# Attention stage: the order of context, query, look-up and scores, and the comparison one unit ahead

## The chip, the core and the metric

The program runs on one core of one Trainium2 chip. The metric is the device time of one execution in microseconds (us). Before the change it is 2713.99 us, the median of 3 runs (2712.55 to 2718.63). The core has five engines that run side by side, each taking its own instructions strictly in order and waiting on semaphores for the others: PE (TensorE, matmuls and transposes through the matrix array), DVE (VectorE), ACT (ScalarE), POOL (GpSimd) and SP (SyncE, which here only issues DMAs).

## What is computed

The model has two layers on x (4 sequences of 512 tokens, 512 wide). Layer 0 is a latent cross-attention with 16 heads followed by a feed-forward net whose weights are given as indices into a table of 16 values. Layer 1 is a sparse learned adjacency (top 153 of 512 affinities in a row, taken from the context) and a mixture of 64 experts. The part that the change touches is the first, cut to what matters:

```python
q_hk  = layernorm(x) @ Wq.T                       # per head: 512 -> 128
q_big = rope(q_hk @ w_kc_q)                       # per head: 128 -> 384
scores = (q_big @ W_qr) . (kv_r @ W_kr)           # per head: 512 x 512
attn  = softmax(scores)
out  += (attn @ kv_r) @ w_kc_kv @ Wo              # added over the 16 heads
w     = lut[idx]                                  # ghost_linear: weights looked up by index
thr   = top_k(sim, 153)[-1]                       # adjacency: threshold of each row
```

The look-up of the feed-forward weights and the top-k of the adjacency have nothing to do with the attention; the kernel does them in the background of the attention stage, a sixty-fourth of the first and a sixty-fourth of the second beside each piece of attention.

## The kernel before, in words

The kernel has four stages one after the other: preparation, attention (`phase_attention`, from about 115 us to 1575 us of the profile), feed-forward and mixing, experts. Only attention is changed. It is cut into 64 units: head h (16 of them) times sequence b (4 of them), unit number u = 4h + b. Each engine has its own loop over heads, written as `body(0)`, a hardware loop over heads 1 to 14, and `body(15)`; within a body the four units are unrolled. The order of the instructions on each engine is written out by hand, and the engines meet at counting semaphores (`need` and `wait_ge` wait until a semaphore has reached a count).

What PE does in unit u, in this order (line numbers of the profile):

- `turn` (L736): transposes the four 128x512 tiles of the softmax weights of unit u-1 into the banks `ps_t`; ACT copies each into `attnT` (`evac_back`, L596).
- `query` (L715): the product of the rotated query `qrot` with the folded weights `w1`, three full-precision matmuls into the bank `ps_q`. The third waits for `c_add` on POOL (L514), the addition behind the last piece of the rotation (`rope_c`, DVE, L833).
- `context` (L754): softmax weights times values of unit u-1; it waits for the fourth copy of `evac_back`.
- `scores` (L119 to L123) for the tiles 0 and 1. They need the query cut into a high part (ACT copies it, `evac_qp`, L580) and a low part (DVE subtracts, `low_part`, L899).
- `look_up` (L747): 33 short matmuls of `onehot` with the table, into the banks `ps_r`. `onehot` is made on DVE by `spread` (L889), a comparison of the replicated indices `idxr` with 16 values. `onehot` is one buffer: `spread` waits at L888 until the look-up that read it last is done.
- `q_heads` (L681) of unit u+1; `scores` 2; then `output` tiles of u-1, `latent` pieces of u+1 (the rotation's input) and `scores` 3, interleaved.

What DVE does in unit u: `spread`, then some steps of the top-k (`background`; `SHARES` at L440 says which of the 41 steps of a head go to which of the three places of a unit), `low_part` of the query, more top-k, `maxes` of the scores 0 and 1 (L839), more top-k, `low_part` of the next unit's q_heads result, and then the remaining maxima, the additions of the output and the rotation `rope_ab`, `rope_c` of unit u+1.

What ACT does: `evac_back` of u-1, `evac_qp`, `evac_ctx` of u-1, the exponentials 0 and 1, `evac_lut`, `evac_q` of u+1, the exponentials 2 and 3.

SP issues the loads. `replicate` (L467) fetches the indices of one unit in eight broadcast DMAs into the single buffer `idxr`, and waits until the comparison that read it last is done. In `weights(h)` the order is: `wq`, `wc`, `replicate(h,0)`, `w1`, `w2`, the next head's indices, the affinities `aff` (needed by the first top-k step of the head), `replicate` of b = 1, 2, 3.

Of the kernel before, what the change touches and what calls it, by code (L numbers as in the profile page):

```python
# [55 lines left out]
ROUNDS = (TOP - 1) // 8  # L56
# [329 lines left out]
def phase_attention(nc, a, x_sb, xT, kvT, kv, ident, g):  # L386

    with ExitStack() as stack:
# [48 lines left out]
        TOPK_OPS = 2 * ROUNDS + 2  # L437


        SHARES = ((0, 6), (6, 10), (10, 11)), ((11, 15), (15, 19), (19, 21)), \  # L440
                 ((21, 25), (25, 29), (29, 31)), ((31, 35), (35, 39), (39, 2 * ROUNDS + 3))

        def loop(eng, body):

# [5 lines left out]
        @block.sync  # L450
        def _(sp):
            def load(dst, src, h, what):
                sp.dma_start(dst, src[bass.ds(h, 1), :, :].rearrange("o p n -> p (o n)"))\
                    .then_inc(s[what], 16)

            wq_f = wq[:, :, :].rearrange("p k n -> p (k n)")

            def replicate(h, b):
                u = h * 4 + b
                need(sp, s["onehot_made"], u)  # L460
                stand(sp)
                if b == 0:
                    need(sp, s["idx_out"], h * 16)
                stand(sp)
                for r in range(SAME):
                    row = a["idxh"][bass.ds(h, 1), b * SAME + r, :]
                    sp.dma_start(idxr[r * LUT:(r + 1) * LUT, :], row.broadcast_to([LUT, BLOCKS * P]))\  # L467
                        .then_inc(s["idx_rep"], 16)

            def weights(h):  # L470

                need(sp, s["q_full"], h * 4)
                load(wq_f, a["wq"], h, "wq_in")
                need(sp, s["w2_hi"], h)
                need(sp, s["w2_lo"], h)
                load(part_raw[:, :], a["wc"], h, "wc_in")
                if isinstance(h, int) and h == 0:
                    sp.dma_start(rot[:, :, :], a["rot"]).then_inc(s["rot_in"], 16)
                replicate(h, 0)
                need(sp, s["qp_full"], h * 4)  # L480
                load(w1[:, :], a["w1"], h, "w1_in")
                sp.wait_ge(s["wc_hi"], h + 1)
                sp.wait_ge(s["wc_lo"], h + 1)
                stand(sp)
                load(part_raw[:, :], a["w2"], h, "w2_in")

                if not (isinstance(h, int) and h == HEADS - 1):
                    need(sp, s["idx_cast"], h)
                    stand(sp)
                    load(idx[:, :], a["idx"], h + 1, "idx_in")  # L490
                need(sp, s["kept_made"], h)
                need(sp, s["tanh_done"], h)
                load(aff[:, :], a["aff"], h, "aff_in")
                for b in range(1, BATCH):
                    replicate(h, b)

            def body(h):
                weights(h)

            loop(sp, body)  # L500
# [71 lines left out]
        def _(act):  # L572
# [5 lines left out]
            def evac_qp(u):  # L578
                act.wait_ge(s["qp_full"], u + 1)
                act.activation(qp[:, 0, :], ps_q[:, :], ACT.Copy).then_inc(s["qp_evac"], 1)  # L580
# [19 lines left out]
            def evac_ctx(u):  # L600
                act.wait_ge(s["ctx_full"], u + 1)
                need(act, s["o_full"], u * 4)
                act.activation(ctx_raw[:, :], ps_t[1][:, :], ACT.Copy).then_inc(s["ctx_evac"], 1)
                act.activation(ctx[:, 0, :], ps_t[1][:, :], ACT.Copy).then_inc(s["ctx_evac"], 1)  # L604
# [33 lines left out]
            def body(h):  # L638
                for b in range(BATCH):
                    u = h * 4 + b  # L640
                    first = isinstance(h, int) and u == 0
                    last = isinstance(h, int) and u == UNITS - 1
                    if b == 1:
                        high_part(w2, part_raw, "w2", h, "o_full", h * 16)
                    if b == 3 and not last:
                        high_part(wc, part_raw, "wc", h + 1, "cc_full", h * 8 + 8)
                    if not first:
                        evac_back(u - 1)
                    evac_qp(u)
                    if not first:  # L650
                        evac_ctx(u - 1)
                    exps(u, b, (0, 1))
                    evac_lut(u)
                    if not last:
                        evac_q(u + 1)
                    exps(u, b, (2, 3))
                    if b == 1:
                        act.wait_ge(s["aff_in"], h * 16 + 16)
                        need(act, s["kept_made"], h)
                        act.activation(tanh[:, :], aff[:, :], ACT.Tanh, scale=0.5 * AFF_SCALE)\  # L660
                            .then_inc(s["tanh_done"], 1)
                    if b == 1 and not (isinstance(h, int) and h == HEADS - 1):
                        store_indices(h)
                    if b == 3:
                        store(h)
# [8 lines left out]
        def _(pe):  # L674
# [100 lines left out]
            def body(h):  # L775
                for b in range(BATCH):
                    u = h * 4 + b
                    first = isinstance(h, int) and u == 0
                    last = isinstance(h, int) and u == UNITS - 1
                    pb, ph = (b - 1) % 4, h if b else h - 1  # L780
                    nb, nh = (b + 1) % 4, h if b < 3 else h + 1
                    if not first:
                        for j in range(SEQ_T):
                            turn(u - 1, pb, j)
                    query(u, b, h)
                    if not first:
                        context(u - 1, pb)
                    scores(u, b, 0)
                    scores(u, b, 1)
                    look_up(h, b)  # L790
                    if not last:
                        q_heads(u + 1, nb, nh)
                    scores(u, b, 2)
                    if not first:
                        output(u - 1, pb, ph, 0)
                    if not last:
                        latent(u + 1, nb, nh, 0)
                    scores(u, b, 3)
                    if not first:
                        output(u - 1, pb, ph, 1)  # L800
                        output(u - 1, pb, ph, 2)
                    if not last:
                        latent(u + 1, nb, nh, 1, (0,))
                    if not first:
                        output(u - 1, pb, ph, 3)
                    if not last:
                        latent(u + 1, nb, nh, 1, (1,))
# [9 lines left out]
        def _(dve):  # L817
# [63 lines left out]
                    dve.scalar_tensor_tensor(kept[:, :], tanh[:, :], 1.0, left[:, :], ALU.add, ALU.mult)\  # L881
                        .then_inc(s["kept_made"], 1)

            def spread(h, b):

                u = h * 4 + b
                dve.wait_ge(s["idx_rep"], (u + 1) * 16 * SAME)
                need(dve, s["lut_full"], u)  # L888
                dve.tensor_scalar(onehot[:, :], idxr[:, :], g["which"][:, 0:1], None, ALU.is_equal)\  # L889
                    .then_inc(s["onehot_made"], 1)  # L890

            def background(h, share):
                for n in range(*share):
                    topk(h, n)
# [4 lines left out]
                dve.tensor_tensor(pair[:, 1, :], ps[:, :], pair[:, 0, :], ALU.subtract).then_inc(s[name + "_lo"], 1)  # L899

            low_part(qT, ps_q, "q", 0)
            dve.wait_ge(s["rot_in"], 16)
            rope_ab(0, 0)
            rope_ab(0, 1)
# [2 lines left out]
            def body(h):  # L907
                for b in range(BATCH):
                    u = h * 4 + b
                    first = isinstance(h, int) and u == 0  # L910
                    last = isinstance(h, int) and u == UNITS - 1
                    spread(h, b)
                    background(h, SHARES[b][0])
                    low_part(qp, ps_q, "qp", u)
                    background(h, SHARES[b][1])
                    maxes(u, b, (0, 1))
                    background(h, SHARES[b][2])
                    if not last:
                        low_part(qT, ps_q, "q", u + 1)
                    maxes(u, b, (2,))  # L920
                    if not first:
                        add_out(u - 1, (b - 1) % 4, (0,))
                    if not last:
                        rope_ab(u + 1, 0)
                    maxes(u, b, (3,))
                    if not last:
                        rope_ab(u + 1, 1)
                    sums(u, b)
                    if not first:
                        add_out(u - 1, (b - 1) % 4, (1, 2, 3))  # L930
                    if not last:
                        rope_c(u + 1)
# [956 lines left out]
```

## Time and profile before

The profiled execution took 2711.74 us itself; its span from the first to the last instruction is 2708.4 us.

| what | value |
|---|---|
| median of 3 runs | 2713.99 us |
| profiled execution, span | 2711.74 us, 2708.4 us |
| PE busy | 2464.6 us (91%) |
| DVE busy | 2023.0 us (75%) |
| POOL busy | 1178.2 us (44%) |
| ACT busy | 1146.8 us (42%) |
| mean granted clock of PE | 0.965 of full speed |
| PE busy from 1000 to 1400 us, inside attention | 373.98 us of 400 |

How to read it: busy time is averaged over four stages with different limits, so it says that PE is the engine to look at, and no more. What a change in attention is worth has to be read inside attention, in the gaps of PE: which wait ends them, and how often.

### The profile page before, as it was taken

What the parts mean: (1) busy time and instruction counts of PE and PEld (TensorE: products, weight loads), DVE (VectorE), ACT (ScalarE), POOL (GpSimd) and SP (SyncE); (2) the same over time, 40 slices, a digit from 0 to 9 for tenths busy, and PEclk for the clock granted to TensorE, in tenths of its full rate; (3) what the DMA queues carried; (4) which work ended last, traced back from release to release, by engine and by line L of the source; (5) the groups of instructions that cost most, each with busy time, mean ns of one, the idle gap of its engine ahead of it and who ended that gap; (6) DMA issues with size and microseconds to landing.
All of it is one profiled execution on the core that took longest, in us unless ns stands there. A gap on an engine that the chain in (4) does not pass through costs nothing. (4 is left out here: it accounts for less than half of the span.)

```text
span 2708.4 us, 45426 instructions
## 1 busy us (share of the span) xinstructions
PE 2464.6 (91%) x14424; PEld 1828.8 (68%) x14424; DVE 2023.0 (75%) x3428; ACT 1146.8 (42%) x2091; POOL 1178.2 (44%) x1001
## 2 busy tenths in 40 slices
PE   3799999999999999999999989999965999999997
PEld 1456556555555555565556668877855999999997
DVE  4288788888888888888888834566567888888885
ACT  2433333333333333333333433333313666666664
POOL 0133333333333333333333334433514777777774
PEclk7899999999999999999999999999987999999999
DMA  8734443444344434443445240101106999999996
GB/s 259 229 64 89 82 92 62 81 85 92 62 81 85 92 62 81 84 92 62 81 85 88 38 173 0 47 0 46 47 32 221 265 270 268 267 267 270 268 267 120
DMA packets 151958, 335.61 MB, mean 124 GB/s; under 512 B 42640, under 2 KB 62480, under 8 KB 143120
## 3 DMA queue, kind: packets, MB, share of 16 engines
q1 hardware_dynamic: 81056, 242.82, 37.4%
q0 software_dynamic: 28672, 67.13, 11.4%
q10 hardware_dynamic: 42096, 24.25, 3.1%
q14 instruction: 94, 0.77, 0.1%
q8 instruction: 40, 0.66, 0.1%
HBM read 262.41 MB, written 71.70 MB: 123 GB/s over the span
## 5 line engine op out<-in xcount | busy, mean ns | idle before, releaser
L587 ACT ACTIVATE attn<-ps_s,nmax 128x512 f32<-128x512 f32 x256 | 174.9, 685 | 313.1 <-DVE nmax L839 313.1
L509 POOL TENSOR_TENSOR qrot<-prod 128x512 f32<-128x512 f32 x128 | 162.2, 1289 | 326.7 <-DVE prod L823 326.7
L1566 POOL DMA_INDIRECT out<-y_e,rows x128 | 227.1, 1775 | 91.7 <-DMA out<-y_e,rows 37.2
L681 PE MATMUL ps_q<-xT,wq 128*128 128x512 f32 x512 | 247.3, 628 | 9.2 <-DMA wq<-in_wq 9.2
L869 DVE MAX8 top<-left 128x8 f32<-128x512 f32 x304 | 210.9, 694 | 28.0
L754 PE MATMUL ps_t<-attnT,kv 128*128 128x512 f32 x512 | 230.3, 592 | 0.8 <-ACT attnT L596 0.8
L715 PE MATMUL ps_q<-qrot,w 128*128 128x512 f32 x384 | 190.6, 610 | 43.7 <-POOL qrot L514 41.9
L546 POOL TENSOR_TENSOR ctx<-ctx_raw,ctx 128x512 fp32r<-128x512 f32 x64 | 81.5, 1273 | 323.9 <-ACT ctx L604 323.9
L899 DVE TENSOR_TENSOR qT<-ps_q,qT 128x512 fp32r<-128x512 f32 x64 | 44.3, 691 | 209.9 <-ACT qT L576 209.9
L119 PE MATMUL ps_s<-kvT,qp 128*128 128x512 f32 x256 | 151.0, 590 | 49.5 <-DVE qp L899 49.0
L871 DVE MATCH_REPLACE8 left<-top,left 128x512 f32<-128x512 f32 x288 | 194.6, 676 | 0.0
L754 PEld LDWEIGHTS ps_t<-attnT,kv 128*128 128x128 f32 x512 | 97.2, 190 | 123.0 <-issue 122.0
L1555 POOL DMA_INDIRECT xg<-via_xn,rows x128 | 141.1, 1102 | 87.2 <-PE ps_xg L1609 47.4
L681 PEld LDWEIGHTS ps_q<-xT,wq 128*128 128x128 f32 x512 | 96.8, 200 | 108.0 <-issue 98.5
L839 DVE TENSOR_REDUCE nmax<-ps_s 128x1 f32<-128x512 f32 x256 | 168.5, 679 | 0.2
L514 POOL TENSOR_TENSOR qrot<-prod 128x512 f32<-128x512 f32 x64 | 131.3, 2052 | 80.0 <-DVE prod L833 80.0
L823 DVE TENSOR_TENSOR prod<-ps_r,rot 128x512 f32<-128x512 f32 x256 | 163.5, 680 | 0.7 <-PE ps_r L123 0.7
L596 ACT ACTIVATE attnT<-ps_t 128x512 f32<-128x512 f32 x256 | 133.5, 598 | 66.7 <-PE ps_t L736 66.6
L715 PEld LDWEIGHTS ps_q<-qrot,w 128*128 128x128 f32 x384 | 62.8, 189 | 125.5 <-POOL qrot L514 92.2
L1237 POOL TENSOR_TENSOR dn<-ld,dn 128x512 fp32r<-128x512 f32 x44 | 59.8, 1359 | 200.1 <-ACT dn L1170 200.1
L119 PE MATMUL ps_tgu<-xgT,cut_g 128*128 128x256 f32 x512 | 145.4, 284 | 1.4 <-ACT xgT L1664 1.4
L123 PE MATMUL ps_tgu<-xgT,cut_g 128*128 128x256 f32 x512 | 145.2, 284 | 0.3 <-DVE xgT L1743 0.3
(233 smaller groups left out, 7215.7 us busy)
## 6 DMA issues: line engine op xcount, KB each, us to landing
idxr<-via_idxh SPq DMA_DIRECT2D x512, 132.0 KB, 5.2
raw_g<-in_w_gate SPq DMA_DIRECT2D x64, 512.0 KB, 6.2
raw_u<-in_w_up SPq DMA_DIRECT2D x64, 512.0 KB, 7.8
raw_d<-in_w_down SPq DMA_DIRECT2D x64, 512.0 KB, 5.6
idx<-in_idx SPq DMA_DIRECT2D x16, 528.0 KB, 7.7
via_lutgu<-w_gu ACTq DMA_DIRECT2D x16, 352.0 KB, 3.1
fold<-in_woT ACTq DMA_DIRECT2D x4, 1024.0 KB, 21.0
x_sb<-in_x SPq DMA_DIRECT2D x4, 1024.0 KB, 19.3
```

Source lines behind the costliest of these rows:

```text
L119: pe.matmul(out, a_hi, b_hi, start=start, stop=False)
L123: return pe.matmul(out, a_hi, b_lo, start=False, stop=stop)
L509: pool.tensor_tensor(qrot[:, t, :], prod[:, 2 * t, :], prod[:, 2 * t + 1, :], ALU.add)\
L587: act.activation(attn[:, b % 2, j, :], ps_s[j % 2][:, :], ACT.Exp, bias=nmax[:, b % 2, j:j + 1], accum_out=esum[:, b % 2, j:j + 1]).then_i ...
L681: mm = pe.matmul(ps_q[:, :], wq[:, k, :], xT[:, k, b * SEQ:(b + 1) * SEQ], start=(k == 0), stop=(k == KT - 1))
L715: mm = pe.matmul(ps_q[:, :], w1[:, t * P:(t + 1) * P], qrot[:, t, :], start=(t == 0), stop=(t == QT - 1))
L754: mm = pe.matmul(ps_t[1][:, :], kv[:, b * SEQ_T + l, :], attnT[:, l, :], start=(l == 0), stop=(l == SEQ_T - 1))
L823: ins = dve.tensor_tensor(prod[:, t, :], ps_r[r][:, :], rot[:, tab, :], ALU.mult)
L839: dve.tensor_reduce(nmax[:, b % 2, j:j + 1], ps_s[j % 2][:, :], AX, ALU.max, negate=True)\
L869: dve.max(top8[:, :], src[:, :]).then_inc(s["topk"], 1)
L871: dve.match_replace(left[:, :], top8[:, :], src[:, :], LOWEST).then_inc(s["topk"], 1)
L1566: pool.indirect_dma_start(a["acc"][:, :], bass.IndirectOffsetOnAxis(ap=rows[:, qq, n:n + 1], axis=0), y[:, qq % 2, n, :], None, compute_op ...
```

## The change

The program's semaphores, buffers and instructions stay the same in number; their order changes on four engines.

- PE: `context` of u-1 goes ahead of `query` of u, and `look_up` goes from behind the scores 0 and 1 to a place directly behind `query`. The output tiles stay where they were.
- ACT follows: `evac_ctx` ahead of `evac_qp`, and `evac_lut` ahead of the exponentials.
- DVE: the comparison `spread` makes the one-hot tile of the next unit instead of this one. It stands behind the first share of the top-k and ahead of `low_part` of the query. Unit 0's comparison is made before the loop, ahead of the first rotation. The shares of the top-k become 6, 1 and 3 steps in a unit (4 in the last) instead of 6, 4 and 1 or 4, 4 and 2.
- SP: `replicate(h, 1)` goes ahead of `w2`, the next indices and `aff`, behind `w1`.

```diff
-        SHARES = ((0, 6), (6, 10), (10, 11)), ((11, 15), (15, 19), (19, 21)), \
-                 ((21, 25), (25, 29), (29, 31)), ((31, 35), (35, 39), (39, 2 * ROUNDS + 3))
+        SHARES = ((0, 6), (6, 7), (7, 10)), ((10, 16), (16, 17), (17, 20)), \
+                 ((20, 26), (26, 27), (27, 30)), ((30, 36), (36, 37), (37, 2 * ROUNDS + 3))
...
                 load(w1[:, :], a["w1"], h, "w1_in")
+                replicate(h, 1)
                 sp.wait_ge(s["wc_hi"], h + 1)
...
-                for b in range(1, BATCH):
+                for b in range(2, BATCH):
                     replicate(h, b)
...
                     if not first:
                         evac_back(u - 1)
-                    evac_qp(u)
                     if not first:
                         evac_ctx(u - 1)
+                    evac_qp(u)
+                    evac_lut(u)
                     exps(u, b, (0, 1))
-                    evac_lut(u)
...
-                    query(u, b, h)
                     if not first:
                         context(u - 1, pb)
+                    query(u, b, h)
+                    look_up(h, b)
                     scores(u, b, 0)
                     scores(u, b, 1)
-                    look_up(h, b)
...
-            def spread(h, b):
-
-                u = h * 4 + b
+            def spread(u):
+
                 dve.wait_ge(s["idx_rep"], (u + 1) * 16 * SAME)
                 need(dve, s["lut_full"], u)
...
             low_part(qT, ps_q, "q", 0)
+            spread(0)
             dve.wait_ge(s["rot_in"], 16)
             rope_ab(0, 0)
...
-                    spread(h, b)
                     background(h, SHARES[b][0])
+                    if not last:
+                        spread(u + 1)
                     low_part(qp, ps_q, "qp", u)
```

## Rows read from the trace of the kernel before

**Rows 1.** Busy time by stretch, two units: us, engines, PEclk, DMA share, GB/s

```profile
940.03:965.60 25.57, 22.20 (x109) 14.03 (x108) 19.46 (x35) 8.78 (x20) 7.57 (x8) 0.93 0.31 43
965.60:987.23 21.63, 20.74 (x110) 13.27 (x109) 18.14 (x34) 8.70 (x20) 8.82 (x8) 1.00 0.38 63
```

**Rows 2.** Waits of PE, 160 to 1560 us: total us, times, longest

```profile
PE ps_s L119 <- DVE qp L899: 43.7, 13, 3.4
PE ps_q L715 <- POOL qrot L514: 41.9, 49, 0.9
```

**Rows 3.** Timeline of PE, one unit: start, us, engine, line, idle before

```profile
985.38 2.01 PE L736 MATMUL ps_t<-ident,attn 128*128 128x128 f32 x16
987.23 1.88 PE L715 MATMUL ps_q<-qrot,w 128*128 128x512 f32 x4
...
990.96 3.60 PE L754 MATMUL ps_t<-attnT,kv 128*128 128x512 f32 x8
...
995.79 0.99 PE L747 MATMUL ps_r<-g_lutm,onehot 128*128 128x24 bf16 x33
996.63 3.68 PE L681 MATMUL ps_q<-xT,wq 128*128 128x512 f32 x8
```

**Rows 4.** Timeline of DVE, the same unit

```profile
986.32 1.28 DVE L833 TENSOR_TENSOR prod<-ps_r,rot 128x512 f32<-128x512 f32 x2
987.51 1.31 DVE L889 TENSOR_SCALAR onehot<-idxr,g_which 128x4224 bf16<-128x4224 bf16 x1
988.74 0.08 DVE L871 MATCH_VALUE_LOAD left<-top,left 128x8 f32 x1
...
991.85 0.67 DVE L899 TENSOR_TENSOR qp<-ps_q,qp 128x512 fp32r<-128x512 f32 x1
```

**Rows 5.** Timeline of ACT, the same unit

```profile
986.02 2.11 ACT L596 ACTIVATE attnT<-ps_t 128x512 f32<-128x512 f32 x4 [1.52 <-PE ps_t L736]
991.16 0.60 ACT L580 ACTIVATE qp<-ps_q 128x512 fp32r<-128x512 f32 x1 [3.03 <-PE ps_q L715]
```

**Rows 6.** Timeline of POOL: c_add without and with a comparison beside it

```profile
940.50 1.26 POOL L514 TENSOR_TENSOR qrot<-prod 128x512 f32<-128x512 f32 x1 [1.30 <-DVE prod L833]
...
987.67 2.27 POOL L514 TENSOR_TENSOR qrot<-prod 128x512 f32<-128x512 f32 x1 [1.30 <-DVE prod L833]
```

**Rows 7.** Timeline of DVE and of PE, a head's first unit

```profile
942.05 1.82 DVE L889 TENSOR_SCALAR onehot<-idxr,g_which 128x4224 bf16<-128x4224 bf16 x1 [1.64 <-issue]
...
948.93 0.68 DVE L899 TENSOR_TENSOR qp<-ps_q,qp 128x512 fp32r<-128x512 f32 x1
...
949.74 0.79 PE L119 MATMUL ps_s<-kvT,qp 128*128 128x512 f32 x1 [3.37 <-DVE qp L899]
```

**Rows 8.** Busy time by stretch: PEclk (third from the end) behind two gaps

```profile
950.00:951.00 1.00, 1.00 (x3) 0.81 (x4) 0.90 (x3) 0.00 (x0) 0.00 (x0) 0.50 0.92 118
...
1571.40:1572.00 0.60, 0.58 (x3) 0.49 (x4) 0.00 (x0) 0.00 (x0) 0.00 (x0) 1.00 0.00 0
```

**Rows 9.** Timeline of PE behind the last unit

```profile
1565.20 3.70 PE L754 MATMUL ps_t<-attnT,kv 128*128 128x512 f32 x8 [0.79 <-ACT attnT L596]
...
1571.42 0.50 PE L119 MATMUL ps_t<-w,ctx 128*128 128x512 f32 x1 [2.52 <-POOL ctx L546]
```

**Rows 10.** Start of attention: timelines of SP, DVE, PE; landing of aff

```profile
115.97 4.44 SPq L467 DMA_DIRECT2D idxr<-via_idxh  x8
...
121.87 0.43 SPq L453 DMA_DIRECT2D affin<-via_aff  x1
...
131.00 1.86 DVE L889 TENSOR_SCALAR onehot<-idxr,g_which 128x4224 bf16<-128x4224 bf16 x1 [0.72 <-DMA idxr<-via_idxh]
133.98 0.69 DVE L869 MAX8 top<-affin 128x8 f32<-128x512 f32 x1 [1.12 <-DMA affin<-via_aff]
...
139.49 0.80 PE L119 MATMUL ps_s<-kvT,qp 128*128 128x512 f32 x1 [5.35 <-DVE qp L899]
...
DMA to landing us min/median/max: 3.1/4.5/12.0
```

## The prediction, made before the run

> **What bounds the kernel now.** I read the page first: PE is busy for 91% of the span and no other engine comes near, so the gaps of PE are what a change of order can fill or widen. Then the busy time by stretch, unit by unit [rows 1]: an ordinary unit of attention lasts 21.63 us and holds 20.74 us of PE work, DVE is busy for 18.14 us of it; the first unit of a head lasts 25.57 us. Three of the four units of a head are like the first kind (21.56, 21.63 and 21.69 us), so PE bounds attention and waits only about 0.9 us in such a unit. Then the waits of PE [rows 2] say where: 49 times 0.85 us in `query` for `c_add` on POOL, and 13 times 3.37 us ahead of the scores for the query's low part on DVE. The second kind is the first unit of a head [rows 7]: behind the jump of the loop DVE starts 1.64 us late, makes the comparison, does six top-k steps, and only then subtracts. It has a price beyond the gap: behind it the granted clock is 0.50, the lower of PE's two levels (1.2 instead of 2.4 GHz) [rows 8], and the same matmuls take 22.20 instead of 20.74 us [rows 1], 1.46 us more. In all, what the change could win back in attention is 41.9 + 43.7 + 13 x 1.46 = 104.6 us.
>
> **The change part by part.** I walk through an ordinary unit in the new order and write T for the start of its transposes.
>
> *The old waits go.* `query` is now behind `context`, some 3.6 us later [rows 3]. `c_add` takes 1.26 us without a comparison beside it and 2.27 us with one [rows 6]; it starts about 2.3 us behind T (987.67 against 985.38 [rows 3, 6]), so that it ends 4.6 us behind T at the latest, and the third part of `query` comes some 8 us behind T (2.8 us to the start of `context`, below, 3.6 for it and 1.9 for the first two parts [rows 3]). The 41.9 us go entirely. The 3.37 us go in the form they had, with the clock loss.
>
> *A wait ahead of `context`.* Until now `query` covered the copies of the transposed tiles. Now `context` stands directly behind the transposes and waits for the fourth copy. ACT starts the copies 0.64 us behind T and ends them 2.11 us later, 2.75 us behind T [rows 5]; the transposes leave PE free 1.85 us behind T [rows 3]. That is 0.90 us of gap in each of 63 units. The trace has this order once, behind the last unit: 0.79 us [rows 9]. Ends 0.79 and 0.90; I take 0.90, as it comes from the ordinary unit.
>
> *A wait ahead of the scores.* The comparison is said to be one unit ahead, but `onehot` is one buffer. For unit u+1 the wait at L888 asks that look-up u is done, and look-up u runs in this same unit, directly behind `query`. The comparison therefore can't start before it, and `low_part` of this unit's query is queued behind the comparison on DVE, with scores 0 and 1 and all that follows on PE waiting for it. The six top-k steps ahead of it don't matter: they take about 5.1 us (943.87 to 948.93 [rows 7]) and DVE starts them 2.1 us behind T, with the end of `rope_c` [rows 4], or 3.8 us at the loop's jump, so that it is at the comparison by about 9 us; the look-up ends near 10 us (2.8 to the start of `context`, 3.6 for it, 2.8 for `query` at the pace of 1.88 us for four of its six passes, 0.84 for itself [rows 3]). From the end of the look-up on PE: about 0.20 us until another engine sees it (the lag from `query` to `evac_qp`, 990.96 to 991.16 [rows 3, 5]); 1.23 us of comparison (987.51 to 988.74 [rows 4]); 0.81 us from the start of the subtraction to the first score matmul (948.93 to 949.74 [rows 7]). Sum 2.24 us of PE gap in units 0 to 62; the last has no comparison behind it and waits only for copy and subtraction behind `query`, 0.20 + 0.60 + 0.81 less the look-up of 0.84 us [rows 3], 0.77 us. The floor of this chain is with no lag, 2.04 us.
>
> Sum of the new waits of units 1 to 63: 62 x (0.90 + 2.24) + 0.90 + 0.77 = 196.4 us against 104.6 us, so +91.8 us.
>
> *What stays hidden.* The top-k steps have moved between the shares, not grown. One step behind `low_part` fits before score 0 is done, and the three behind the maxima end about 5 us behind the first score matmul, while the next `low_part` comes at about 6.2 us, behind two scores, `q_heads` (3.68 us [rows 3]) and its copy; the rest of the unit then runs in the old order. `evac_ctx` and the subtraction on POOL come earlier than before, and the look-up's copies have 10 us until `latent` needs their banks. `replicate` may start behind the comparison, needs 4.44 us of issuing [rows 10] and some 5 us of landing, and has about 24 us. On SP it delays `w2`, the indices and `aff` of a later head by those 4.4 us; all have more than that to spare except at the start. If this cover were gone (indices 5 us late in every head), 16 x 5 = 80 us would come on top; nothing in the rows speaks for it.
>
> *The start.* In head 0 nothing is ahead. `replicate(0,1)` waits for unit 0's comparison, which waits for its indices until 131.00 and ends at 132.86; its eight issues take 4.44 us, and `w2`, indices and `aff` come behind, so `aff` is issued at about 138.4 instead of 121.87 [rows 10]. Landing takes 4.5 us in the median and 12.0 us at worst [rows 10], which was this very transfer, behind a crowd of others; I take 7. The first top-k step then starts at 145.4 instead of 133.98, the scores 5.51 us later as before plus a comparison of 1.23 us: 152.1 instead of 139.49, +12.6 us (with landings of 4.5 and 12.0 us: +10.1 and +17.6). The rotation, put behind the comparison, is late too but ends well before.
>
> *The clock.* The gap of 2.24 us lies between one of 2.52 us, behind which the clock was still 1.00 [rows 8, 9], and those of 3.37 us, behind which it fell all 13 times [rows 2, 7, 8]. By the nearest row the clock holds. But that is one row, so I charge 1.46 us to one unit in five: 62 / 5 x 1.46 = 18.1 us; ends 0 and 62 x 1.46 = 90.5 us.
>
> The Trainium skill, "TensorE: Matmul & The Clock Gate", section "A second HAM failure mode: psum-queue depth-cycling", tells of a kernel in which short idle spells between groups of matmuls, if they come often enough, set the clock swinging between its two levels. In the old order the 49 short gaps cost no clock (1.00 in an ordinary unit [rows 1]); by that rule the new, longer gaps would, and the sum would be the upper end.
>
> *The sum.* The profiled execution took 2711.74 us (its span 2708.4 and 3.3 around it), 2.3 us under the median of the runs. 2711.7 + 91.8 + 12.6 + 18.1 = 2834 us.
>
> **The rivals.** *The clock falls in every unit.* For it: two gaps a unit, one of 2.24 us, and the certain loss behind 3.37 us [rows 7, 8]. Against it: the 2.52 us gap. 2711.7 + 91.8 + 12.6 + 90.5 = 2907 us.
>
> *The comparison doesn't block.* If the look-up were seen as done when DVE arrives (because DVE runs later than I think, or the count asked for is met earlier), `low_part` follows at once and each unit waits 0.90 + 0.77 us: 63 x 1.67 + 12.6 - 104.6 = +13 us, 2725 us. For it speaks only that I have no row of a comparison behind a look-up; against it the code at L888.
>
> *The other side: the scores never wait.* If the query's parts were ready when the look-up ends, only the wait ahead of `context` would remain: 62 x 0.90 + 0.9 + 12.6 - 104.6 = -35 us, 2677 us. It decides at the first score matmul: the change is faster when the gap there is under (104.6 - 12.6) / 63 - 0.90 = 0.56 us a unit. For it: DVE idles 3.5 us in a unit [rows 1]. Against it: copy and subtraction alone outlast the look-up by 0.77 us.
>
> **How the numbers follow.** The forecast of 2834 has 0.70, the clock in every unit 0.17, the comparison that doesn't block 0.06, scores without a wait 0.04, other 0.03 (slower). Low end: no clock loss, `context` at 0.79, no lag (62 x 0.20), landing in 4.5 us: 2711.7 + 91.8 + 10.1 - 6.9 - 12.4 = 2794, with the uncertainty of the run 2788. High end: the clock rival, 2905. A difference under 0.2% (5.4 us) can't be told from none; faster by more than that has 0.04, within it 0.02, slower 0.94.
>
> **What would show it.** In the profile after: the wait of `query` for `c_add` gone and `c_add` at 1.26 us; `context` waiting some 63 times 0.8 to 0.9 us for ACT's copy; the first score matmul waiting some 62 times 2.2 us for the low part, with the comparison right ahead of it on DVE, started by the look-up; units of about 23.9 us, all four alike; the first scores near 152 us; the granted clock in attention between 0.93 and 1.00. I am wrong if the comparison ends before `query` does, if the gap at the scores is under 1 us, or if the clock falls in most units.

## The result, and the profile after

The changed kernel takes 2862.01 us (median of 4 runs, 2856.06 to 2871.05) against 2713.88 us: 1.0548 times as long, 95% interval 1.0534 to 1.0562. The forecast was 2834, within 2788 to 2905. The profiled execution took 2860.9 us, its span 2858.8 us.

The page of the changed kernel, busy time of the engines:

```profile
PE 2493.2 (87%) x14424; PEld 1860.0 (65%) x14424; DVE 2034.1 (71%) x3428; ACT 1157.3 (40%) x2091; POOL 1146.1 (40%) x1001
```

The instructions are as many as before, and PE's share has fallen from 91% to 87%: PE waits more. The busy time by stretch, from one start of the transposes to the next; the first is an ordinary unit, the second a head's first one, as in [rows 1]:

```profile
1000.12:1023.94 23.82, 20.92 (x108) 13.51 (x107) 18.83 (x34) 8.76 (x19) 8.07 (x9) 1.00 0.61 111
1023.94:1050.20 26.26, 22.57 (x108) 14.26 (x107) 18.51 (x34) 8.74 (x19) 8.51 (x9) 0.94 0.42 75
```

An ordinary unit takes 23.82 us instead of 21.63, with about the same 20.9 us of PE work. The waits of PE over attention say what fills it (total us, times, longest), as in [rows 2]:

```profile
PE ps_s L119 <- DVE qp L899: 142.9, 63, 3.7
PE ps_t L755 <- ACT attnT L597: 49.1, 64, 0.8
```

`query` waits for `c_add` nowhere any more. In its place `context` (now L755) waits for ACT's copies and the first score matmul for DVE's low part, both in nearly every unit. The timeline of PE in one unit (start, us, and the wait ahead of it in brackets), as in [rows 3]:

```profile
976.36 2.01 PE L737 MATMUL ps_t<-ident,attn 128*128 128x128 f32 x16
...
979.12 3.70 PE L755 MATMUL ps_t<-attnT,kv 128*128 128x512 f32 x8 [0.75 <-ACT attnT L597]
...
982.66 2.74 PE L716 MATMUL ps_q<-qrot,w 128*128 128x512 f32 x6
...
985.23 0.98 PE L748 MATMUL ps_r<-g_lutm,onehot 128*128 128x24 bf16 x33
...
988.37 0.49 PE L119 MATMUL ps_s<-kvT,qp 128*128 128x512 f32 x1 [2.16 <-DVE qp L899]
```

The timelines of DVE and of ACT in the next unit, as in [rows 4, 5], show why the scores wait:

```profile
1006.47 0.68 DVE L872 MATCH_REPLACE8 left<-top,left 128x512 f32<-128x512 f32 x1
...
1010.17 1.32 DVE L889 TENSOR_SCALAR onehot<-idxr,g_which 128x4224 bf16<-128x4224 bf16 x1 [3.02 <-PE ps_r L748]
1011.40 0.68 DVE L899 TENSOR_TENSOR qp<-ps_q,qp 128x512 fp32r<-128x512 f32 x1
```

```profile
1009.28 0.60 ACT L581 ACTIVATE qp<-ps_q 128x512 fp32r<-128x512 f32 x1 [1.49 <-PE ps_q L716]
```

DVE has done its six top-k steps and stands idle for 3.02 us in front of the comparison, which waits for this unit's look-up. ACT's copy, all that the subtraction needs, is done at 1009.88, but the subtraction starts at 1011.40, behind the comparison.

POOL's `c_add`, as in [rows 6], now without a comparison beside it:

```profile
1002.46 1.27 POOL L515 TENSOR_TENSOR qrot<-prod 128x512 f32<-128x512 f32 x1 [1.30 <-DVE prod L834]
```

A head's first unit, timelines of DVE and PE, as in [rows 7]: the pause of DVE at the loop's jump is 3.40 us instead of 1.64, so the comparison comes late and the scores wait 2.93 us.

```profile
1029.62 0.69 DVE L870 MAX8 top<-affin 128x8 f32<-128x512 f32 x1 [3.40 <-issue]
...
1034.72 1.31 DVE L889 TENSOR_SCALAR onehot<-idxr,g_which 128x4224 bf16<-128x4224 bf16 x1
```

```profile
1036.77 0.49 PE L119 MATMUL ps_s<-kvT,qp 128*128 128x512 f32 x1 [2.93 <-DVE qp L899]
```

The start of attention, timelines of SP, DVE and PE, as in [rows 10]: `aff` is issued 16.9 us later, and the first scores come 14.7 us later.

```profile
138.76 0.43 SPq L453 DMA_DIRECT2D affin<-via_aff  x1
```

```profile
147.45 0.69 DVE L870 MAX8 top<-affin 128x8 f32<-128x512 f32 x1 [8.71 <-DMA affin<-via_aff]
```

```profile
154.20 0.79 PE L119 MATMUL ps_s<-kvT,qp 128*128 128x512 f32 x1 [11.68 <-DVE qp L899]
```

**The clock.** Reading the granted clock of attention in steps of 2 us and adding half of PE's busy time at the lower level gives the time lost to it: before 21.9 us in 13 falls, after 37.5 us in 21. All losses below are read in this way, from 160 us to the last `context`.

### The profile page after: what moved, and what is told of

Read it like the earlier page. It is cut to its first block and busy times, and to the rows that moved or that the text cites. A ratio compares the mean times of both kernels' runs of the same rounds, so it can differ in the third digit from the quotient of the medians.

```text
span 2858.8 us, 45370 instructions
## 1 busy us (share of the span) xinstructions
PE 2493.2 (87%) x14424; PEld 1860.0 (65%) x14424; DVE 2034.1 (71%) x3428; ACT 1157.3 (40%) x2091; POOL 1146.1 (40%) x1001
## 5 line engine op out<-in xcount | busy, mean ns | idle before, releaser
L510 POOL TENSOR_TENSOR qrot<-prod 128x512 f32<-128x512 f32 x128 | 162.2, 1289 | 655.8 <-DVE prod L824 655.8
L755 PE MATMUL ps_t<-attnT,kv 128*128 128x512 f32 x512 | 236.8, 605 | 49.1 <-ACT attnT L597 49.1
L119 PE MATMUL ps_s<-kvT,qp 128*128 128x512 f32 x256 | 139.8, 546 | 155.4 <-DVE qp L899 154.5
L840 DVE TENSOR_REDUCE nmax<-ps_s 128x1 f32<-128x512 f32 x256 | 175.8, 687 | 53.3 <-PE ps_s L123 53.1
L889 DVE TENSOR_SCALAR onehot<-idxr,g_which 128x4224 bf16<-128x4224 bf16 x64 | 84.8, 1325 | 156.9 <-PE ps_r L748 149.6
L755 PEld LDWEIGHTS ps_t<-attnT,kv 128*128 128x128 f32 x512 | 92.0, 189 | 156.2 <-issue 91.8
L682 PEld LDWEIGHTS ps_q<-xT,wq 128*128 128x128 f32 x512 | 108.5, 212 | 121.7 <-issue 104.8
L716 PE MATMUL ps_q<-qrot,w 128*128 128x512 f32 x384 | 176.4, 595 | 0.0
L119 PEld LDWEIGHTS ps_s<-kvT,qp 128*128 128x128 f32 x256 | 51.4, 201 | 183.4 <-issue 150.1
L119 PE MATMUL ps_tgu<-xgT,cut_g 128*128 128x256 f32 x512 | 145.4, 284 | 1.4 <-ACT xgT L1666 1.4
L123 PE MATMUL ps_tgu<-xgT,cut_g 128*128 128x256 f32 x512 | 145.2, 284 | 0.3 <-DVE xgT L1745 0.3
L120 PE MATMUL ps_tgu<-xgT,cut_g 128*128 128x256 f32 x512 | 144.6, 282 | 0.0
L119 PE MATMUL ps_tgu<-xgT,cut_u 128*128 128x256 f32 x512 | 143.9, 281 | 0.0
```

The lines of the kernel that those rows point to most:

```text
L119: pe.matmul(out, a_hi, b_hi, start=start, stop=False)
L120: pe.matmul(out, a_lo, b_hi, start=False, stop=False)
L123: return pe.matmul(out, a_hi, b_lo, start=False, stop=stop)
L682: mm = pe.matmul(ps_q[:, :], wq[:, k, :], xT[:, k, b * SEQ:(b + 1) * SEQ], start=(k == 0), stop=(k == KT - 1))
L716: mm = pe.matmul(ps_q[:, :], w1[:, t * P:(t + 1) * P], qrot[:, t, :], start=(t == 0), stop=(t == QT - 1))
L755: mm = pe.matmul(ps_t[1][:, :], kv[:, b * SEQ_T + l, :], attnT[:, l, :], start=(l == 0), stop=(l == SEQ_T - 1))
```

## The experiments

Two theories stood against each other. *A*: the comparison, held by this unit's look-up and queued ahead of the low part, is the main cost. *B*: PE's new order is the cost, because `context` no longer covers the query's copy and subtraction, wherever the comparison stands. All differences are against the changed kernel unless the text says before.

**The comparison behind the low part.**

```diff
-                    if not last:
-                        spread(u + 1)
                     low_part(qp, ps_q, "qp", u)
+                    if not last:
+                        spread(u + 1)
```

> The changed kernel (2862 us) with the comparison for the next unit behind low_part of the query instead of ahead of it. Theory A (the comparison, held by this unit's look-up, stands in the way of low_part): the gap of PE at the first score matmul falls from 2.16 us (2.93 in a head's first unit) to about 0.8 us (1.8 in the first unit), 49 x 1.4 + 13 x 1.1 = 83 us less; with gaps this short the clock falls in few units, another 20 to 35 us less: about 2750 us. Theory B (PE's new order is the cost: with context ahead of query nothing covers the query's copy and subtraction, wherever the comparison stands): the gap stays above 1.5 us and the time within 25 us of 2862.

Measured: 2778.17 us, 1.023 of before (1.0213 to 1.0247). The waits of PE over attention in this kernel:

```profile
PE ps_s L119 <- DVE qp L899: 71.8, 63, 3.4
PE ps_t L755 <- ACT attnT L597: 49.0, 64, 0.8
```

Timeline of PE, the first score matmul of a head's first unit and of the next one:

```profile
991.09 0.79 PE L119 MATMUL ps_s<-kvT,qp 128*128 128x512 f32 x1 [2.92 <-DVE qp L899]
...
1016.16 0.49 PE L119 MATMUL ps_s<-kvT,qp 128*128 128x512 f32 x1 [0.68 <-DVE qp L899]
```

The wait ahead of the scores halves, 142.9 to 71.8 us; the clock loss falls from 37.5 to 27.9 us. A holds: moving one instruction past one other takes 84 of the 148 us away. It is 28 us short of the estimate of 2750. Of these 12 are waits (71 us less instead of 83), as a head's first unit still waits some 2.9 us: its pause at the jump has grown to 60.6 / 13 = 4.7 us, by a row in the last section. Most of the rest is the clock, which gave back 10 us instead of 20 to 35.

**Query ahead of context again.**

```diff
-                    if not first:
-                        context(u - 1, pb)
                     query(u, b, h)
+                    if not first:
+                        context(u - 1, pb)
                     look_up(h, b)
...
-                    if not first:
-                        evac_ctx(u - 1)
                     evac_qp(u)
+                    if not first:
+                        evac_ctx(u - 1)
```

> The changed kernel with query ahead of context again on PE (and evac_qp ahead of evac_ctx on ACT); look-up still ahead of the scores, comparison still ahead of low_part. Theory A: the wait of context for the copies goes (49 us), the gap at the first score matmul stays at 2.2 us, since the comparison still starts with the look-up's end; the third part of query may wait up to 0.1 us for c_add, which takes 1.26 us: about 2813 us. Theory B: context covers the query's copy and subtraction again, so the gap at the scores goes too: 2700 us or less.

Measured: 2864.84 us, no faster than the changed kernel. The waits of PE over attention:

```profile
PE ps_s L119 <- DVE qp L899: 157.3, 62, 4.2
```

Timeline of PE, the first score matmul of an ordinary unit:

```profile
1016.43 0.49 PE L119 MATMUL ps_s<-kvT,qp 128*128 128x512 f32 x1 [2.16 <-DVE qp L899]
```

Both forecasts of the time missed. What A said of an ordinary unit came: the wait of `context` is gone (49 us), and the wait at the scores stays, 2.16 us, though `context` now covers the copy and the subtraction, so B falls. But in a head's first unit the gap grew to between 3.5 and 4.2 us, so that the wait at the scores rose by 14 us in all, and the clock gave back the rest: 47 falls and 85.8 us lost, instead of 21 and 37.5. The clock fell behind 33 of the 49 gaps of 2.1 to 2.2 us, instead of 12 of 51 in the changed kernel, and behind all 13 longer ones.

**The start undone.**

```diff
-                replicate(h, 1)
                 sp.wait_ge(s["wc_hi"], h + 1)
...
-                for b in range(2, BATCH):
+                for b in range(1, BATCH):
...
-            spread(0)
             dve.wait_ge(s["rot_in"], 16)
             rope_ab(0, 0)
             rope_ab(0, 1)
             rope_c(0)
+            spread(0)
```

> The changed kernel with the two edits undone that delay the start: unit 0's comparison behind the first rotation again, and replicate(h,1) behind the load of aff again. Theory A: only head 0 gains: the affinities land at about 134 us again, the scores of unit 0 then wait for the indices of unit 1 (about 143 us) and start at about 145 instead of 154.2 us: 2852 us, and the gap of 2.93 us in a head's first unit stays. Rival: the broadcasts ahead of aff also cause the longer pause of VectorE at the loop's jump (3.2 us instead of 1.7) in every head; then that gap falls to about 2.2 us as well, 13 x 0.77 = 10 us more: 2842 us.

Measured: 2903.54 us, 41 us slower, which neither side expected. The first scores come at 149.31 instead of 154.20 us, 4.9 us earlier where 9 were forecast. But in the other heads the broadcasts of `replicate(h,1)`, behind `aff` again, run at the loop's jump. The waits of DVE over attention, the pause at the jump, and the busy time by stretch around one (last two numbers: share of the DMA engines, GB/s):

```profile
DVE top L869 <- issue: 77.3, 13, 6.3
```

```profile
953.00:955.00 2.00, 1.26 (x6) 0.54 (x4) 0.45 (x1) 0.93 (x2) 1.48 (x2) 1.00 0.88 148
955.00:957.00 2.00, 2.00 (x6) 0.89 (x5) 0.00 (x0) 0.00 (x0) 0.80 (x1) 1.00 1.13 295
957.00:959.00 2.00, 2.00 (x6) 0.95 (x5) 0.00 (x0) 1.08 (x2) 0.12 (x1) 1.00 0.14 22
```

The pause is 5.9 us a head, and in this one the first top-k step starts at 959.28, some 2 us behind the end of the traffic. PE's wait at the scores rises from 142.9 to 177.1 us and the clock loss from 37.5 to 63.2. The rival had the right link, broadcasts and pause, and the wrong sign: in the rhythm of the changed kernel, having `replicate(h,1)` early is what shortened the pause.

**The order alone**, on the kernel before.

```diff
-                    query(u, b, h)
                     if not first:
                         context(u - 1, pb)
+                    query(u, b, h)
+                    look_up(h, b)
                     scores(u, b, 0)
                     scores(u, b, 1)
-                    look_up(h, b)
...
-                    evac_qp(u)
                     if not first:
                         evac_ctx(u - 1)
+                    evac_qp(u)
+                    evac_lut(u)
                     exps(u, b, (0, 1))
-                    evac_lut(u)
```

> The kernel before (2714 us) with the order of PE and ACT alone changed: context, query, look-up, scores; comparison, shares of the top-k and SyncE as before. Theory A: c_add's wait goes (42 us); context waits 0.75 us in 63 units (49 us), the scores 0.8 us in some 50 units and about 2 us in a head's first unit instead of 3.37 (66 us instead of 44), and the clock is lost in fewer than 13 units: about 2725 us, between 2705 and 2740. Theory B: the order makes most of the loss: above 2800 us.

Measured: 2745.58 us, 1.0109 of before (1.0092 to 1.0126). This is 5.6 us above the range given, and far under B's 2800. Timeline of PE, the first score matmul of a head's first unit and of the next one, and the busy time by stretch behind the first:

```profile
968.08 0.49 PE L119 MATMUL ps_s<-kvT,qp 128*128 128x512 f32 x1 [1.72 <-DVE qp L899]
...
992.09 0.49 PE L119 MATMUL ps_s<-kvT,qp 128*128 128x512 f32 x1 [0.68 <-DVE qp L899]
```

```profile
970.00:972.00 2.00, 2.00 (x4) 0.93 (x3) 1.90 (x5) 0.23 (x1) 0.00 (x0) 0.50 0.24 30
```

The order costs 30 us of the 148: it trades the waits for `c_add` and half of the long ones for 0.68 and 0.8 us in each unit. The waits make 18 us of it (55.6 and 48.4 us against 43.7 and 41.9), and the first scores come 5 us later, at 144.93. What I missed is the clock: gaps of 1.72 us still lost it in every one of the 13 heads of the loop (14 falls in all). The 33 us between this kernel and the one with the comparison behind the low part are the start (7 us), the wait at the scores (16 us, nearly all in a head's first unit), the clock (4 us) and 5 us that I can't place.

**A longer gap.**

```diff
                     if not last:
                         spread(u + 1)
-                    low_part(qp, ps_q, "qp", u)
                     background(h, SHARES[b][1])
+                    low_part(qp, ps_q, "qp", u)
```

> The changed kernel (2862 us) with the one top-k step that follows low_part of the query put between the comparison and low_part: the same work, a gap at the first score matmul longer by one step, 0.8 us (about 3.0 us instead of 2.16, 3.7 instead of 2.93 in a head's first unit), 62 x 0.8 = 50 us. Theory A1 (the clock is lost by the length of the gap): with 3 us nearly all units lose it, some 40 more than now at 1.7 us, 68 us more: about 2980 us. Theory A2 (the length is not what decides, as 1.72 us lost the clock in every head in the kernel with the order alone, and 2.16 us in 47 units with query first): the number of losses may go either way, the waits alone give 2912 us.

Measured: 3027.63 us. The waits of PE over attention:

```profile
PE ps_s L119 <- DVE qp L899: 169.8, 63, 2.8
PE ps_t L755 <- ACT attnT L597: 48.3, 63, 0.8
```

The wait grew by 26.9 us, half of what I said; the clock fell behind all 62 gaps of 2.7 to 2.8 us (64 falls in all), and 184.8 us are lost. That is what A1 says, but it doesn't show that the length decides: the unit's rhythm changed with it, from 23.8 to 27.3 us. Each fall costs 2.9 us, not 1.46, because the clock stays low for about twice as long. Busy time by stretch, the second piece of 2 us behind a gap, in the kernel before and here (granted clock third from the end):

```profile
952.00:954.00 2.00, 2.00 (x37) 1.30 (x36) 2.00 (x5) 0.57 (x1) 0.00 (x0) 0.77 0.25 30
...
1028.00:1030.00 2.00, 2.00 (x4) 0.94 (x3) 1.73 (x4) 1.25 (x4) 0.00 (x0) 0.50 1.10 135
```

**The first share of a head's first unit** cut from 6 to 4 steps.

```diff
-        SHARES = ((0, 6), (6, 7), (7, 10)), ((10, 16), (16, 17), (17, 20)), \
-                 ((20, 26), (26, 27), (27, 30)), ((30, 36), (36, 37), (37, 2 * ROUNDS + 3))
+        SHARES = ((0, 4), (4, 6), (6, 9)), ((9, 15), (15, 16), (16, 19)), \
+                 ((19, 25), (25, 27), (27, 30)), ((30, 36), (36, 37), (37, 2 * ROUNDS + 3))
```

> The changed kernel with a first share of 4 top-k steps instead of 6 in a head's first unit (the two go to the later shares). If the 2.93 us gap there is the pause at the loop's jump pushing the comparison past the look-up's end, it falls to 2.16 us like the others: 13 x 0.77 = 10 us less, 1.6 us less at the start: about 2850 us, apart from the clock, which may move by 10 us either way. If not, the gap stays at 2.93.

Measured: 2824.42 us. The waits of PE over attention:

```profile
PE ps_s L119 <- DVE qp L899: 133.1, 63, 2.2
```

The longest gap is 2.2 us: all units wait alike, and 9.8 us are gone, as expected. The time fell by 38 us, because the clock falls 7 times instead of 21 and loses 13.2 instead of 37.5 us. That is more than the 10 us allowed for it. The start missed: the first scores come at 156.62, 2.4 us later instead of 1.6 us earlier.

**The comparison in DVE's idle place**, on the kernel before: PE's and ACT's order as before, the comparison for the next unit behind the maxima 0 and 1, no top-k step ahead of the low part in a head's first unit.

```diff
+        SHARES = ((0, 0), (0, 3), (3, 6)), ((6, 12), (12, 15), (15, 18)), \
+                 ((18, 24), (24, 27), (27, 30)), ((30, 36), (36, 38), (38, 2 * ROUNDS + 3))
...
                 load(w1[:, :], a["w1"], h, "w1_in")
+                start = isinstance(h, int) and h == 0
+                if not start:
+                    replicate(h, 1)
...
             rope_c(0)
+            spread(0)
...
-                    spread(h, b)
...
                     maxes(u, b, (0, 1))
+                    if not last:
+                        spread(u + 1)
                     background(h, SHARES[b][2])
```

> The kernel before (2715 us) with its order of PE and ACT, and the comparison one unit ahead behind the maxima 0 and 1, where VectorE idles for 2.8 us; top-k shares 0,3,3 / 6,3,3 / 6,3,3 / 6,2,3 steps; replicate(h,1) behind w1 except in head 0; unit 0's comparison behind the first rotation. Theory A: no comparison stands beside c_add or ahead of low_part, so c_add takes 1.26 us and query waits under 0.1 us for it (42 us gone); in a head's first unit no top-k step stands ahead of low_part, so even a pause of 4 us at the loop's jump leaves no gap (44 us and 22 us of clock gone); head 0 starts its scores some 5 us earlier: about 2605 us. Theory B (what the comparison costs is only moved): the comparison between the maxima and the next low_part delays q's low part and latent, 1 us in each unit: 2665 us or more.

Measured: 2606.59 us, 0.9591 of before (0.9575 to 0.9607): faster than both kernels. The busy time by stretch of two units and the waits of PE over attention (all of them):

```profile
946.76:967.38 20.62, 20.62 (x109) 13.26 (x107) 18.83 (x34) 8.64 (x19) 8.25 (x9) 1.00 0.57 83
967.38:988.17 20.79, 20.79 (x108) 13.10 (x107) 15.39 (x28) 8.57 (x19) 7.58 (x9) 1.00 0.71 141
```

```profile
PE ps_t L739 <- DVE x_sb L852: 1.0, 1, 1.0
PE ps_r L123 <- DVE qT L901: 0.4, 2, 0.2
```

PE is busy from end to end of a unit, and from 162 us on no clock is lost. Here the look-up runs behind the scores, and the comparison waits 0.21 us for it, where it waits at all, in a place where nobody waits for DVE. Timeline of DVE:

```profile
957.27 1.32 DVE L891 TENSOR_SCALAR onehot<-idxr,g_which 128x4224 bf16<-128x4224 bf16 x1 [0.21 <-PE ps_r L750]
```

The start missed: the first scores come at 141.57, not earlier than before. The comparison's place and the shares of the top-k changed together here, so what each of them gave is not shown.

**The same with SyncE's order as before.** The edit is the one above without the lines on `start`.

> The same as the kernel with the comparison in VectorE's idle place, but with SyncE's order as before in every head: replicate(h,1) behind aff. If the pause of VectorE at the loop's jump ends with the traffic of the broadcasts, it grows by 2 to 3 us against that kernel, to about 6 us, and low_part of a head's first unit comes too late by 1 to 2 us: 13 x 1.5 = 20 us more, and the clock with it in some heads. If the pause has another cause the two are within 5 us.

Measured: 2612.02 us, 0.9613 of before (0.9597 to 0.9629), 5.4 us more, at the edge of the 5 us set for no link. The pause grew only from 4.8 to 5.5 us (62.4 and 71.0 us over 13 jumps), and the scores wait 4.1 us in all. This pair tells little; the start undone tells more.

## Why the prediction was right, and which terms were off

The mechanism was the one forecast. Three terms were too small, by 28.4 us together: the clock (16.5), the jump (9.8) and the start (2.1). That the sum came out so near is in part luck, since the new waits were priced 13.4 us too high and cancel half of that.

- *The old waits go.* Right: `c_add` is at 1.27 us, and nothing waits for it.
- *A wait ahead of context.* Right in place; 0.75 us in the unit shown, 49.1 us over attention, against 0.90 us and 63 x 0.90 = 56.7 us. The row of the last unit (0.79 us) was the better of the two ends.
- *A wait ahead of the scores.* Right: 2.16 us in ordinary units against 2.24, by the chain that I set up: look-up, comparison, subtraction. The experiment that swaps the two DVE instructions shows it as the cause of 84 of the 148 us.
- *The cover at the loop's jump.* This step missed. I took DVE's pause at 1.64 us from [rows 7] and had the comparison wait for the look-up there as elsewhere, with all four units alike. My 3.8 us behind T even counted the old comparison, which no longer stood ahead of the top-k steps; without it the rows give 2.0 us (942.05 against 940.03). The pause became 3.2 us (41.6 us over 13 jumps), the first step came 5.7 us behind T (1029.62 against 1023.94), and DVE itself was late: 9.8 us by the experiment on the first share.
- *The start.* Predicted +12.6, measured +14.7 us. The landing of `aff` took 8.6 us, I had taken 7.
- *The clock.* The mis-sized term: 37.5 us lost instead of 18.1, while 21.9 instead of 19.0 us of the old loss went: net +15.6 instead of -0.9 us. I charged 12 falls at 1.46 us; there were 21 at 1.8 us, as 3 of them lasted twice as long as the others. Of the 21, 12 lie behind the 51 gaps of 2.1 to 2.2 us, the one in five that I had put down without a row for it, so that count is luck; the other 9 lie behind the longer gaps of a head's first unit, which I hadn't foreseen.

The account of the execution starts from the busy time between the first scores and the last `context`, before and after (us, PE busy first):

```profile
139.49:1565.20 1425.71, 1337.09 (x6802) 850.22 (x6802) 1163.96 (x2090) 545.74 (x1195) 518.46 (x489) 0.98 0.44 78
...
154.20:1711.21 1557.01, 1361.22 (x6769) 876.93 (x6770) 1173.76 (x2089) 555.00 (x1193) 489.34 (x486) 0.97 0.40 71
```

This stretch grew by 131.3 us. PE's idle time in it grew by 107.2, of which the jump is 9.8 and the waits are 97.4, where I had 110.8; its busy time grew by 24.1, of which the clock is 15.6 and 8.5 I can't place. To this come the start, +14.7; the part behind attention, +4.4, which is within the spread of single runs; and -1.2 around the span. The sum is +149.2, as 2860.9 - 2711.7.

Of the rivals, the clock in every unit (2907 us by its own sum, though the range ended at 2905) did not come here, but it did in the kernel whose gaps are 0.55 us longer. The Trainium skill, "TensorE: Matmul & The Clock Gate", section "A second HAM failure mode: psum-queue depth-cycling", tells of a kernel in which frequent short idle spells set the clock swinging; here 21 falls in 63 units, and 64 with the longer gap, agree with it. The 50 gaps of 0.6 to 0.7 us with the comparison behind the low part cost no fall.

What stays open is which gaps cost the clock. Their length does not settle it: gaps of 2.1 to 2.2 us lost it 6 times of 62 with the smaller first share, 12 of 51 in the changed kernel, and 33 of 49 with query first; 1.72 us lost it in each of 13 heads; 2.52 us behind the last unit of before kept it [rows 8, 9]. The kernels also differ in how often the gaps come and in what PE does between them, and no run separates these. My step of taking the nearest row by length was therefore unsound, whatever number it gave.

## What to carry to other kernels

Moving work one step ahead does not free it if its buffer is still single: the wait for the last reader moves with it, so look what is queued behind the waiting instruction on its engine, and put the work where that engine idles anyway. Here the same comparison cost 84 us by standing in front of a critical subtraction (of the 148 us of the whole change) and, with the top-k shares fitted to it, a kernel with it in the idle place was 109 us faster than before. And price a new gap of PE with the clock at both levels: where one edit removed 49 us of waits, the clock loss rose by 48 us.

## What the runs showed of the hardware

**The pause at a loop's jump grows with the DMA traffic.** DVE's pause, seen as "issue" ahead of its first instruction of a head, was 1.7 us on average before (22.4 / 13), 3.2 after, 4.7 with the comparison behind the low part, 5.9 with the start undone, and 1.8 with the longer gap, where SyncE's order is that of the changed kernel but the units are longer. In the kernel before, the traffic ends near 940 us, and DVE starts at 942.05 [rows 7]; busy time by stretch there:

```profile
938.00:940.00 2.00, 2.00 (x18) 1.78 (x17) 2.00 (x4) 1.18 (x3) 1.20 (x1) 1.00 1.09 258
940.00:942.00 2.00, 2.00 (x7) 0.80 (x6) 0.42 (x1) 0.89 (x2) 1.50 (x2) 1.00 0.02 5
```

With the start undone it ends near 957.2 and DVE starts at 959.28. The waits of DVE over attention with the comparison behind the low part, where the pause is 4.7 us, and with the longer gap:

```profile
DVE top L870 <- issue: 60.6, 13, 5.1
...
DVE top L870 <- issue: 23.9, 13, 2.0
```

In heads 1 to 15 the start undone moves nothing but the broadcasts in SyncE's order, so there an edit shows that their place sets the pause. The Trainium skill, "Runtime: NRT & Kernel Launch", section "Instruction fetch mechanics", says that a taken branch whose target isn't loaded makes the engine fetch it by DMA before it goes on. The traces fit that: they hold packets of the kind "instruction", and at each of the 13 jumps in all ten kernels one of them starts 1.96 to 2.49 us ahead of DVE's first instruction, while the pauses run from 1.64 to 6.26 us. What grows is the time until this packet starts. With the comparison in the idle place it starts near 972.5 us while the data traffic goes on to 974.0, and DVE starts at 974.50, 2 us behind the packet and half a microsecond behind the traffic. The DMA queues from 972.3 to 972.7 us (packets, MB, share), the busy time by stretch, and the timeline of DVE there:

```profile
q14 instruction: 1, 0.01, 5.1%
...
973.50:974.00 0.50, 0.50 (x2) 0.19 (x1) 0.00 (x0) 0.00 (x0) 0.00 (x0) 1.00 1.00 128
974.00:974.50 0.50, 0.50 (x2) 0.19 (x1) 0.00 (x0) 0.00 (x0) 0.00 (x0) 1.00 0.09 19
...
974.50 0.69 DVE L901 TENSOR_TENSOR qp<-ps_q,qp 128x512 fp32r<-128x512 f32 x1 [4.89 <-issue]
```

Which engine a packet is for, the trace doesn't say. That DVE waits for its own instructions, and that they wait behind the data, is a match in time and not shown.

**The comparison slows a POOL instruction beside it.** `c_add` took 2.27 us beside the comparison and 1.26 us alone [rows 6]; on average it went from 2.06 us before to 1.27 after. In the changed kernel the comparison meets another POOL instruction, the first addition of the look-up's parts. The timeline of POOL in two units; on average this addition took 0.68 us before and 1.03 after:

```profile
1011.07 0.96 POOL L530 TENSOR_TENSOR lsum<-lparts 128x264 f32<-128x264 bf16 x1 [1.93 <-ACT lparts L612]
...
1035.00 1.57 POOL L530 TENSOR_TENSOR lsum<-lparts 128x264 f32<-128x264 bf16 x1 [2.09 <-ACT lparts L612]
```

The delay has moved from an instruction that PE needed to one that no engine is seen waiting for.
